# Sums over all rows of V, taken as 64 one-column products ahead of block 0

## The diff under test

The sum over all rows is taken from V and beta, with V as the stationary operand and one column of beta as the moving one, in 64 accumulating products ahead of block 0. It gives the sum in its final place, and the copy, the spread, the inverted weights `iw8` and the two products per part in block 0 go. GpSimd may scale a part of V only after it was summed. The slice weight products wait for the first roots. The fourth early mask is made after the first column of glo.

```diff
@@ gpsimd
                 for c in range(PARTS):
                     k = 4 * c
+                    pool.wait_ge(s_cs, c + 1)
                     pool.tensor_tensor(V[:, k:k + 4, 1:D], ...)
@@ tensor
             pe.wait_ge(s_Vc, NSB)
+            pe.wait_ge(s_rq, 1)
             for h in range(H):
                 mm(pW[:, h * G:(h + 1) * G], Wx_n[:, h, :], WslT[:, :], stop=False)
                 last = mm(pW[:, h * G:(h + 1) * G], identf[0:1, :], bsB[0:1, :], start=False)
             last.then_inc(s_tr, 1)
 
+            def sum_v(c):
+
+                for k in range(4 * c, 4 * c + 4):
+                    last = mm(pL[:, 0:1], V[:, k, :], beta[:, k:k + 1], start=k == 0, stop=k == NT - 1)
+                last.then_inc(s_cs, 1)
+
+            pe.wait_ge(s_be, 1)
+            for c in range(2):
+                sum_v(c)
             pe.wait_ge(s_mx, 1)
             pe.transpose(pST[0:2, 0:P], tm[:, 0:2], identf[:, :]).then_inc(s_mxT, 1)
+            for c in range(2, 4):
+                sum_v(c)
             pe.wait_ge(s_m2, 1)
             mm(pST[:, 256:258], ones[0:2, :], m2[:, 2:4]).then_inc(s_mb, 1)
-            def sum_v(c, weights):
...
-            def sum_g(c):
-
-                k = 4 * c
-                for half in (ghi, glo):
-                    last = mm(pL[0:8, :], iw8[:, c, :], half[:, k:k + 4, :].rearrange("p a d -> p (a d)"),
-                              start=c == 0 and half is ghi, stop=c == PARTS - 1 and half is glo)
-                last.then_inc(s_cs, 1)
-
-            def spread_v(rows):
...
+            for c in range(4, PARTS):
+                sum_v(c)
...
                         products(s, n)
-                        if behind == 0 and n % GPM == 0:
-                            pe.wait_ge(s_i8, 2)
-                            sum_g(n // GPM)
...
                 stream(0, 0, False)
-                spread_v(8)
                 zero_slices()
@@ vector
             rsqrt(N64(8, 4), N64(4, 4), N64(12, 4), bits64[:, :, :])
+            dve.sem_inc(s_rq, 1)
...
             link(stt(out=beta[:, :], in0=N64(6), scalar=C0, in1=N64(5), op0=ALU.mult, op1=ALU.max))
+            dve.sem_inc(s_be, 1)
...
             early_mask()
-            early_mask()
             dve.wait_ge(s_flag, 1)
 
-            def sum_of_all(rows):
-
-                dve.wait_ge(s_cs, NT // 4)
-                dve.tensor_copy(csum[0:rows, :], pL[0:rows, :]).then_inc(s_csc, 1)
-
             def isolated():
 
-                dve.wait_ge(s_bsum, 1)
+                dve.wait_ge(s_cs, PARTS)
                 ts(isol[:, :], pL[:, 0:1], TINY, None, ALU.mult).then_inc(s_ic, 1)
...
                 tts(glo[:, :, 0], N64(19), ghi[:, :, 0].bitcast(F32), ALU.subtract).then_inc(s_gl, 1)
+                make_mask(0, NMB - 1)
...
                 for c in range(2):
                     lower_g(c)
-                dve.reciprocal(N64(17), N64(19)).then_inc(s_iw, 1)
-                dve.wait_ge(s_iw, 1)
-                iwv = N64(17).rearrange("p (c i) -> p c i", i=4)
-                dve.tensor_copy(iw8[:, :, 0:4], iwv).then_inc(s_i8, 1)
-                dve.wait_ge(s_i8, 1)
-                tts(iw8[:, :, 4:8], iwv, iw8[:, :, 0:4].bitcast(F32), ALU.subtract).then_inc(s_i8, 1)
                 for h in range(NMB, NM + MHEAD):
                     make_mask(0, h)
                     if h - 2 < PARTS:
                         lower_g(h - 2)
                     if h == 10:
                         slice_weight()
-                sum_of_all(8)
-                isolated()
+                        isolated()
```

More of the change, by code:

```diff
@@ L208, in gnn_ffn @@
         n64 = sb("n64", [P, 20, NT], F32, gs)
-        csum = sb("csum", [8, 4 * P], F32, gs)
-        iw8 = sb("iw8", [P, NT // 4, 8], F32R, gs)
         Wt = sb("Wt", [P, H * G], F32, gs)
@@ L335, in gnn_ffn @@
         s_bv = sem("V_statistics_done")
-        s_iw = sem("w_inverted")
         s_P = sem("V_weighted")
@@ L350, in gnn_ffn @@
         s_flag = sem("flag_ready")
-        s_cs = sem("column_sums")
-        s_csc = sem("column_sums_copied")
-        s_i8 = sem("inverted_w_split")
+        s_rq = sem("first_roots_of_V_ready")
+        s_be = sem("beta_ready")
+        s_cs = sem("V_sums")
         s_wexp = sem("w_ready")
@@ L380, in gnn_ffn @@
         s_ic = sem("isolated_count_set")
-        s_bsum = sem("V_sums_spread")
         s_wx = sem("W_x_centred")
@@ L1153, in _ @@
             last.then_inc(s_tr, 1)
+            def sum_v(c):
[5 more added lines that the diff above has]
+                sum_v(c)
             pe.wait_ge(s_mx, 1)
             pe.transpose(pST[0:2, 0:P], tm[:, 0:2], identf[:, :]).then_inc(s_mxT, 1)
+            for c in range(2, 4):
+                sum_v(c)
             pe.wait_ge(s_m2, 1)
             mm(pST[:, 256:258], ones[0:2, :], m2[:, 2:4]).then_inc(s_mb, 1)
-            def sum_v(c, weights):
-                k = 4 * c
-                mm(pL[0:4, :], weights[:, k:k + 4], V[:, k:k + 4, :].rearrange("p a d -> p (a d)"),
-                   start=c == 0, stop=c == PARTS - 1).then_inc(s_cs, 1)
-            def sum_g(c):
-                k = 4 * c
-                for half in (ghi, glo):
-                    last = mm(pL[0:8, :], iw8[:, c, :], half[:, k:k + 4, :].rearrange("p a d -> p (a d)"),
-                              start=c == 0 and half is ghi, stop=c == PARTS - 1 and half is glo)
-                last.then_inc(s_cs, 1)
-            def spread_v(rows):
[L1175 to L1180, removed]
+            for c in range(4, PARTS):
+                sum_v(c)
             def transposes(s, m):
@@ L1368, in _ @@
             with pe.Else():
-                for c in range(PARTS):
-                    sum_v(c, beta)
-                spread_v(4)
                 pe.wait_ge(s_gh2, 1)
@@ L1943, in _ @@
             with dve.Else():
-                sum_of_all(4)
+                make_mask(0, NMB - 1)
                 isolated()
```

## What the kernel has to compute

```python
h_in = logmap0(fun7, c)                       # N = 8192 rows, 128 columns; V and beta in the kernel give it
h = h_in @ W_att
e = h @ a_att[:F_] + (h @ a_att[F_:]).T
att = jnp.where(adj > 0, e, MASK_FILL)        # adj is 8192 x 8192
att = jax.nn.softmax(att, axis=1)
h_prime = att @ h
...
x = x + _L0_gnn_ref(_layernorm(x, axis=-1), adj, 1, ...)
x = x + _L0_ffn_ref(_layernorm(x, axis=-1)[None], ...)[0]
```

## Baseline

| | us |
|---|---|
| median of 3 runs | 954.44 |
| the profiled execution | 955.22, its span 953.4 |
| TensorE busy / VectorE / ScalarE / GpSimd | 901.0 / 703.3 / 695.7 / 205.4 |
| slice weight products (16) on TensorE | 34.22 to 41.6 |
| VectorE: last step of the root chain (L1614) starts | 44.59 |
| VectorE: beta (L1664) starts | 49.63 |
| VectorE: flag (L1680) starts | 54.27 |
| GpSimd scales V in 16 parts | 56.91 to 80.84 |
| first product of block 0 / last one ends | 60.65 / 109.33 |
| from group pair to group pair in block 0, e.g. 85.87 to 88.69 | 2.81 |
| of it: two lots of four products, eight transposes | 0.91 + 0.98, 0.46 |
| first product of block 1 | 115.02 |
| TensorE's granted clock 111 to 116, 117 to 119, 120 to 121 | 1.00, 0.50, 1.00 |

### One profiled run, no edit

The page is one execution under the profiler, slowest core; times in us unless marked ns, Lnnn a source line. Parts: engine busy times, 40 slices in busy tenths (PEclk is TensorE's granted clock), DMA queues, the critical chain, the costliest instruction groups (busy, mean ns, idle before and its releaser), DMA issues.

```text
span 953.4 us, 18553 instructions
## 1 busy us (share of the span) xinstructions
PE 901.0 (95%) x5953; PEld 704.1 (74%) x5953; DVE 703.3 (74%) x1444; ACT 695.7 (73%) x1157; POOL 205.4 (22%) x152
## 2 busy tenths in 40 slices
PE   6759999999999999999999999999999999799998
PEld 6637677777777777777777777776767676578998
DVE  5989466787787878787878786969696966865434
ACT  4348588878787878787888888888888887543430
POOL 0063001122222222231313131313131313400000
PEclk9769999999999999999999999999999999799999
DMA  6958999999999999999999999999999986045862
GB/s 200 356 200 339 399 378 397 386 380 408 383 408 384 401 389 392 399 394 398 393 397 396 395 392 398 385 407 380 413 378 413 381 343 229 12 180 215 295 198 89
DMA packets 92744, 326.04 MB, mean 342 GB/s; under 512 B 7816, under 2 KB 13320, under 8 KB 88864
## 3 DMA queue, kind: packets, MB, share of 16 engines
q1 hardware_dynamic: 85936, 301.41, 82.5%
q10 hardware_dynamic: 6768, 24.12, 6.3%
HBM read 301.39 MB, written 24.12 MB: 341 GB/s over the span
## 4 chain that ended last, share of the span: by engine, by line
PE 69%; DVE 20%; issue 6%; ACT 3%; DMA 1%; POOL 1%; ACTq 0%; DVEq 0%; SPq 0%
PE acc L1107 39%; PE pair L1107 12%; PE tp L1190 9%; PE pST L1107 5%; DVE mask L1590 4%; DVE r L1825 3%; PE tp L1504 2%; DVE lg L1827 2%; ACT adjT L958 2%; DVE r L1834 2%; DVE vst L1549 1%; PE tp L1258 1%; DVE xst L1543 1%; DMA xs<-in_x_dram 1%; PE pair L1221 1%
## 5 line engine op out<-in xcount | busy, mean ns | idle before, releaser
L958 ACT ACTIVATE adjT<-tp 128x1024 fp32r<-128x1024 uint8 x512 | 493.6, 1034 | 82.1 <-PE acc L1107 53.9
L1107 PE MATMUL acc<-adjT,ghi 128*128 128x512 f32 x1024 | 432.7, 423 | 14.1 <-ACT adjT L958 10.4
L1107 PE MATMUL acc<-adjT,glo 128*128 128x512 f32 x1024 | 403.2, 394 | 0.0
L1590 DVE TENSOR_SCALAR mask<-adj 128x2048 uint8<-128x2048 int32 x256 | 337.2, 1327 | 59.2 <-PE tp L1190 55.9
L1107 PEld LDWEIGHTS acc<-adjT,ghi 128*128 128x128 f32 x1024 | 193.7, 189 | 64.7 <-ACT adjT L958 23.0
L1107 PEld LDWEIGHTS acc<-adjT,glo 128*128 128x128 f32 x1024 | 194.2, 190 | 35.9 <-issue 3.6
L1190 PEld LDWEIGHTS tp<-identb,mask 128*128 128x128 bf16 x2048 | 118.0, 99 | 74.9 <-issue 62.4
L1190 PE MATMUL tp<-identb,mask 128*128 128x128 bf16 x2048 | 160.5, 222 | 2.1 <-DVE flag L1680 2.1
L723 POOL TENSOR_TENSOR sw<-es,r 128x1024 f32<-128x1024 f32 x29 | 76.6, 2643 | 170.8 <-DVE r L1836 170.8
L695 POOL TENSOR_TENSOR c<-c,expo 128x8 f32<-128x8 f32 x16 | 26.3, 1641 | 267.2 <-ACT c L876 262.9
L1825 DVE TENSOR_REDUCE r<-pair 128x16 f32<-128x1024 f32 x28 | 34.2, 1220 | 48.9 <-PE pair L1107 48.9
(11 more groups left out here) (365 smaller groups left out, 997.8 us busy)
## 6 DMA issues: line engine op xcount, KB each, us to landing
adj<-in_adj_dram SPq DMA_DIRECT2D x128, 2048.0 KB, 13.2
slice_weights_scratch<-sw ACTq DMA_DIRECT2D x15, 1024.0 KB, 9.4
swl<-slice_weights_scratch SPq DMA_DIRECT2D x10, 1024.0 KB, 5.3
inT<-slice_weights_scratch SPq DMA_DIRECT2D x5, 1024.0 KB, 7.6
xs<-in_x_dram SPq DMA_DIRECT2D x16, 256.0 KB, 6.7
xin<-in_x_dram ACTq DMA_DIRECT2D x16, 256.0 KB, 7.0
x_scratch<-x ACTq DMA_DIRECT2D x16, 256.0 KB, 6.4
out_dram<-lg SPq DMA_DIRECT2D x16, 256.0 KB, 2.1
```

The lines of the kernel that those rows point to most:

```text
L958: act.activation(adjT[:, n % NAT, :], tp8[m % NTP][:, n % GPM, :], ACT.Copy, bias=-FLOOR)\
L1107: return pe.matmul(out_ap, lhsT, rhs, start=start, stop=stop)
L1590: ts(mask[:, h % NMB, :, :], adjb[q % NBUF].rearrange("p (a h j) -> p a h j", a=TA, h=MPQ)[:, :, h % MPQ, :], 0, FLOOR, ALU.is_gt, ALU.add ...
```

## On the chip

Change in run time: +1.7%.

| | before | after |
|---|---|---|
| median, us | 954.45 (4 runs, 953.39 to 954.64) | 967.0 (965.83, 966.16, 967.85, 979.46) |
| ratio of times, 95% interval | 1 | 1.0172 (1.013 to 1.0214) |
| span of the profiled execution, us | 953.4 | 964.1 |
| mean granted clock of it | 0.976 | 0.968 |

The change made the kernel slower, by 12.6 us between the medians. The ratio takes in the run of 979.46; the medians alone give 1.0131.

A forecast was written before the change was run, and what follows sets the result against it. TensorE's order in the first 127 us was taken to bound: block 0 starts 26 us later, wins part back by block 1, and the 9.9 us lost there give 964 us, range 948 to 969.

The forecast's parts named there:

- Half clock throughout: Ahead of block 0: the 64 one-column products keep the clock at half, at 0.44 us each instead of 0.234.
- The start of block 0: Flag near 63.9 instead of 54.4, sums end at 83.9, first transposes near 86.6: block 0 starts 26 us later.
- What comes back in block 0: Block 0 takes about 39 us instead of 48.7, its boundary about 1 us, and the 1.8 us clock dip goes.
- The sum: At block 1: it starts at 126.7 instead of 116.8, so 9.9 us are lost, which gives 964 us.
- The other side: Ahead of block 0: the clock rises during the sums, they cost 15 us instead of 28; 948 us, faster 0.24.
- The rival: The other side's case: block 0 starts near 70 and ends near 109, 948 us; chance of faster 0.24.

## Afterwards

### Why the prediction was right in direction and short in size

**The main cause.** The kernel got slower because 64 one-column float32 products were put in front of block 0 and ran at half clock. They took 27.3 us (54.46 to 82.41, less the two small products between), and every transpose of block 0 waited behind them. What they cost in the end was measured on two kernels in which the instructions of the last part, the mixer behind the 16 blocks, were moved by 60 instructions that never run: with the sums the kernel took 962.45 us, without them 947.3, so 15.2 us. The rest of the change is a gain of about 6 us (947.3 against 953.39 for the kernel before, whose own runs lay between 950.0 and 955.51).

**Half clock throughout.** It was forecast that narrow products would keep the granted clock at 0.50 although TensorE never pauses, at 0.44 us each. Right: 0.427 us each. It is shown and not only argued, for the same products made 128 columns wide raised the clock within 5 us and then cost 0.225 us each, and the kernel took 955.63 us instead of 966.41. More work was 10.8 us faster. The Trainium skill, "TensorE: Matmul & The Clock Gate", section "Part 1: The HAM clock gate", says that "the default state is throttled, and activity releases the throttle". The wide products agree with that; the narrow ones show that a TensorE without any pause can remain at 1.2 GHz for 28 us.

**The start of block 0.** Forecast: the flag, which the first transposes of block 0 waited for before the change, near 63.9, the sums done at 83.9, the first product near 86.6. Measured: 62.9, 82.4 and 84.9. The slice weight products, held back by the change, bear a fifth of that delay: put back to their early place, they let the first product come at 80.3. The prediction called TensorE free from 41.6 to 60.65 before the change; it had 3.7 us of work between 50 and 60, block 0's first transposes among it. The sum sets these behind the sums and isn't touched by it.

**What comes back in block 0.** Forecast: 48.7 us become 39, the step from block 0 to block 1 about 1 us, and the clock dip behind it goes. Measured: 38.9, 1.1, and no dip. The 24.2 us by which the first product of block 0 came later were 9.9 at the first product of block 1 and 8.1 at ScalarE's copy of acc that ends block 15. The forecast had 9.9 there, so the front was over-sized by 1.8 us, nearly all of it in the start of block 0 (86.6 for 84.9).

**The sum, where a step failed.** The prediction took the loss at the start of block 1 and added it to the time of before, so a change of all that lies behind was put at nothing, without a reason. That step failed. The part behind the last block took 153.9 us instead of 151.3, with a stall of 2.35 us on TensorE, between two products that had nothing to wait for. And one run of four took 979.46 us, 13 us more than the others. The median, 967.0, lies inside the range of 948 to 969; with the long run the ratio is 1.0172, and 1.0172 x 954.45 = 970.9 lies above it. The long run was not traced. One of the kernel with the early slice weight products was (973.86 us): its last part took 166.9 us, with the clock at half for 32 us behind such a stall. So the long run may well stand in the same part; why it comes in some runs only is open.

Sixty instructions in a branch that is never run moved that part's code: the stall went, the time fell from 966.41 to 962.45 us, and four runs lay within 0.9 us. The two medians were measured beside the kernel before at 952.28 and 953.39, so the step is 4 to 5 us; that much of the measured loss is not the sums' but the code's place. The 15.2 us of the sums, less the 6 of the rest, give 9, near the forecast's 9.9. That closeness is in part luck, as the early part was over-sized by 1.8 us.

**The other side.** The rival had the clock rise during the sums, block 0 start near 70, and 948 us. Its condition came true only with the wide products. Even then the first eight sums and the slice weight products in front were at half clock and block 0 started at 74.0. The last block still ended 2.1 us earlier than before the change, but the last part took 154.0 us instead of 151.3, with a stall of 3.08 us, and the kernel took 955.63.

**What isn't settled.** The early mask that was moved was not tried alone, nor the wide products with the last part's code shifted. The long runs of the changed kernel were not traced. Why the clock in the last part falls for longer in some runs than in others is open (behind the 3.08 us stall of the wide products it stayed at 1.00), and so is what the stall is.

### What to carry to other kernels

A gap on an engine's timeline is no free room when the work put into it stands in order ahead of the critical work: price it at the clock that it will run at, and look at what it delays. The small float32 products here cost the same with 1 column and with 128 to within 4% at either clock (0.43 and 0.45 us at half), and the wide ones were the faster by raising the clock. When a variant's time doesn't fit its own front, compare the parts that the change doesn't touch, and shift the code with instructions that never run before believing a difference of half a per cent.

### What was unexpected about the hardware

Without the sums the kernel ended its last block 7.0 us earlier than before the change and took the same time (952.27 against 952.28). Moving the code of the last part by 60 instructions that never run was worth 5 us (952.27 to 947.3, with the kernel before at 952.28 and 953.39 beside them). In the traces the part behind the last block went from 156.7 to 150.1 us; 3.6 of these 6.6 us are the stall itself, 0.9 come before it, and the rest behind it, where the clock had fallen. And a float32 product with 128 stationary columns cost 0.225 us with 128 moving columns at full clock, and in the kernel before 0.234 with a single one, there over 8 rows.
